# The last sum of a row made by accumulating DMA transfers inside SBUF instead of identity matmuls

## The diff under test

The twelve identity matmuls and the four copies out of PSUM that made x1 are gone. In their place POOL issues four DMA transfers per row, SBUF to SBUF, that add their source to x: the two halves (eight images, 512 KB) of the matrix part, and then, each when the transfer of the matrix part of its half has landed, the two halves of the scalar part. POOL waits for that landing in its own queue, ahead of its other work of the turn. Whoever read x1 after the copies (the store, the second statistics, ln_x1) waits for the second transfer of each half, and so does VectorE ahead of `inp`, which overwrites the source of the scalar part. The first matmuls of the turn no longer wait for copies out of PSUM.

```diff
 @block.sync
                     if has_last(r):
-                        sp.wait_ge(x1_copied, NGRP * r)
-                        sp.sem_inc(sync_step, 1)
+                        for h in range(2):
+                            sp.wait_ge(x1_ready[h], 16 * r)
+                            sp.sem_inc(sync_step, 1)
                         sp.dma_start(x1_rows[bass.ds(r - 1, 1)]...
...
 @block.tensor
-                    if has_last(r):
-                        for g in range(4):
-                            if g < 2:
-                                pe.wait_ge(squares, square_at(r - 1, "scalar_coef", g))
-                            else:
-                                pe.wait_ge(x1_copied, NGRP * (r - 1) + g - 1)
-                            pe.wait_ge(chain, chain_at(r - 1, "scalar_part", g // 2))
-                            add_up(g % 2, g, x_of(m, -1), PAS[(m + 1) % 2], VV).then_inc(x1_sums, 1)
-
                     def bx(g):
                         if g >= 2:
                             pe.wait_ge(chain, chain_at(r, "inp", g - 2))
                         elif has_last(r):
-                            pe.wait_ge(x1_copied, NGRP * (r - 1) + g + 3)
+                            pe.wait_ge(squares, square_at(r - 1, "scalar_coef", g))
...
 @block.gpsimd
+                    if has_last(r):
+                        x_last = x_of(m, -1)
+                        for h in range(2):
+                            pool.wait_ge(chain, chain_at(r - 1, "matrix_part", h))
+                            pool.sem_inc(pool_step, 1)
+                            nc.gpsimd.dma_start(x_last[:, h * HB:(h + 1) * HB, :], PAS[(m + 1) % 2][:, h * HB:(h + 1) * HB, :],
+                                                accum_op=ALU.add).then_inc(part_added[h], 16)
+                        for h in range(2):
+                            pool.wait_ge(chain, chain_at(r - 1, "scalar_part", h))
+                            pool.wait_ge(part_added[h], 16 * r)
+                            pool.sem_inc(pool_step, 1)
+                            nc.gpsimd.dma_start(x_last[:, h * HB:(h + 1) * HB, :], VV[:, h * HB:(h + 1) * HB, :],
+                                                accum_op=ALU.add).then_inc(x1_ready[h], 16)
                     if has_chain(r):
                         pool.wait_ge(gate_read, NGRP * (r + 1))
...
 @block.scalar
                     def lnx(first):
 
+                        act.wait_ge(x1_ready[first // HB], 16 * r)
...
-                    if has_last(r):
-                        for g in range(NGRP):
-                            if g == 2:
-                                between()
-                            act.wait_ge(x1_sums, NGRP * (r - 1) + g + 1)
-                            nc.scalar.activation(four(x_of(m, -1), g), psA[g % 2][:, :, :], ACT.Identity).then_inc(x1_copied, 1)
-                    else:
-                        between()
+                    between()
...
 @block.vector
+                    if has_chain(r) and has_last(r):
+                        for h in range(2):
+                            v.wait_ge(x1_ready[h], 16 * r)
+
                     inp = lambda g: TT(four(VV, g), psA[g % 2][:, :, :], four(IG, g), M)
...
                     if has_last(r):
-                        v.wait_ge(x1_copied, NGRP * r)
                         if from_row(r, 2):
                             v.wait_ge(norm2_ready, r - 1)
                         for b in range(NB):
+                            if b % HB == 0:
+                                v.wait_ge(x1_ready[b // HB], 16 * r)
                             last = V.bn_stats(stats2[:, b, :], x_of(m, -1)[:, b, :])
```

More of the change, by code:

```diff
@@ L161, in metaformer @@
             n_sums = sem("n_sums")
-            x1_sums = sem("x1_sums")
-            x1_copied = sem("x1_copied")
+            part_added = [sem(f"matrix_part_added{h}") for h in range(2)]
+            x1_ready = [sem(f"x1_ready{h}") for h in range(2)]
+            pool_step = sem("pool_step")
             lnx_ready = sem("lnx_ready")
```

## The computation

```python
xn = _ln_c(x)
forget_gate = sigmoid(xn @ Wf + bf + 2.0)
input_gate = sigmoid(xn @ Wi + bi)
delta = softplus(xn @ Wd + bd) * 0.1
inp = delta * input_gate * (B * xn)          # B, A: complex, from an FFT of the 7x7 taps
def step(h, _):
    return forget_gate * (A * h) + inp, None # complex product, gates on real and imaginary parts
h, _ = jax.lax.scan(step, 0, None, length=16)
x1 = x + h
out = x1 + ffn(_ln_t(x1))
```

## Baseline

| | before |
|---|---|
| time, median of 3 executions | 9408.14 us (9401.59 to 9408.32) |
| the profiled execution: span | 9407.3 us |
| PE (TensorE) busy | 8394.6 us, 89% |
| DVE (VectorE) busy | 7386.8 us, 79% |
| ACT (ScalarE) busy | 6080.2 us, 65% |
| POOL (GpSimd) busy | 3711.3 us, 39% |
| identity matmuls that start from prod_a, 128x512 | 3072 of 642 ns |
| share of DMA time, hardware queue | 21.8% |

### One profiled run, no edit

How to read it: one execution, slowest core, us unless ns; L and a number is a source line. 1 busy time by engine, 2 the same in 40 slices (tenths; PEclk the granted TensorE clock), 3 DMA queues, 4 the chain that set the end, 5 groups by cost and what they waited for, 6 DMA issues and landing times. The chain is left out here.

```text
span 9407.3 us, 120271 instructions
## 1 busy us (share of the span) xinstructions
PE 8394.6 (89%) x29198; PEld 4477.4 (48%) x29198; DVE 7386.8 (79%) x13300; ACT 6080.2 (65%) x12788; POOL 3711.3 (39%) x6789
## 2 busy tenths in 40 slices
PE   7889888889888889888888888898888887999998
PEld 3444444444444444444444444444444444888887
DVE  6888888888888888888888888888888886666665
ACT  5666666666666666666666666666666665555554
POOL 3444444444444544444444444444454442000000
PEclk9999999999999999999999999999999998999999
DMA  1111111111111111111111111111111111788887
GB/s 31 38 38 35 36 35 36 38 38 33 38 33 38 38 38 33 38 33 38 38 38 34 38 33 38 38 38 34 38 33 38 38 38 38 181 203 203 201 199 168
DMA packets 901434, 562.57 MB, mean 60 GB/s; under 512 B 68304, under 2 KB 884304, under 8 KB 884304
## 3 DMA queue, kind: packets, MB, share of 16 engines
q1 hardware_dynamic: 900688, 554.61, 21.8%
HBM read 283.94 MB, written 270.53 MB: 59 GB/s over the span
## 5 line engine op out<-in xcount | busy, mean ns | idle before, releaser
L328 PE MATMUL ps_gate<-gate_w,xn_t 128*128 128x384 f32 x4096 | 1882.8, 542 | 0.0
L269 PE MATMUL ps_add<-prod_a,ident 128*128 128x512 f32 x3072 | 1714.5, 642 | 4.0 <-DVE inp_vec L715 4.0
L414 POOL TENSOR_TENSOR forget_prod<-forget 128x1024 f32<-128x1024 f32 x128 | 395.9, 3093 | 2205.3 <-ACT soft L502 2205.3
L534 ACT ACTIVATE xn<-x_row,nmr_x,rstd_x 128x128 f32<-128x128 f32 x2048 | 826.7, 481 | 542.2 <-POOL nmr_x L406 542.2
L269 PE MATMUL ps_add<-prod_b,ident 128*128 128x512 f32 x2048 | 1155.3, 648 | 0.0
L342 PE MATMUL ps_turn<-ident,xn 128*128 128x128 f32 x2048 | 421.5, 343 | 665.1 <-ACT xn L534 662.7
L269 PEld LDWEIGHTS ps_add<-prod_a,ident 128*128 128x128 f32 x3072 | 608.3, 211 | 557.5 <-issue 523.1
L541 ACT ACTIVATE ln_x<-x_row,nmr_x,rstd_x 128x128 f32<-128x128 f32 x2048 | 817.1, 499 | 1.6 <-POOL nmr_x L406 1.6
L342 PEld LDWEIGHTS ps_turn<-ident,xn 128*128 128x128 f32 x2048 | 327.6, 180 | 1020.7 <-ACT xn L534 770.0
L1100 ACT ACTIVATE y_t<-ps_z,vec 128x256 f32<-128x256 f32 x1056 | 499.4, 473 | 456.8 <-PE ps_z L1034 456.8
L715 DVE TENSOR_TENSOR inp_vec<-ps_add,in_gate 128x512 f32<-128x512 f32 x512 | 340.0, 683 | 568.3 <-PE ps_add L269 568.3
(11 more groups left out here) (179 smaller groups left out, 18488.5 us busy)
## 6 DMA issues: line engine op xcount, KB each, us to landing
x_block<-x_dram SPq DMA_DIRECT2D x264, 512.0 KB, 5.8
x_row<-in_x_dram SPq DMA_DIRECT2D x256, 512.0 KB, 5.3
x_dram<-x_row SPq DMA_DIRECT2D x128, 1024.0 KB, 3.9
out_dram<-out_half SPq DMA_DIRECT2D x1024, 128.0 KB, 3.1
dft_row<-in_dft_dram SPq DMA_DIRECT2D x128, 64.0 KB, 5.1
norm_block<-norm_dram SPq DMA_DIRECT2D x132, 16.0 KB, 3.9
norm_dram<-rstd_x SPq DMA_DIRECT2D x128, 8.0 KB, 1.4
norm_dram<-nmr_x SPq DMA_DIRECT2D x128, 8.0 KB, 1.4
```

The source lines that it names most:

```text
L269: last = nc.tensor.matmul(psA[bank][:, :, :], ident[:, :], four(t, g), start=t is terms[0], stop=t is terms[-1])
L328: last = nc.tensor.matmul(psG[:, b, 0:3 * C], XNT[:, 4 * g + b, :], wg[:, :], start=False, stop=True)
L414: return TT(dst[:, :, :], FG[:, :, 0:H], FG[:, :, H:C], op)
L534: last = nc.scalar.activation(XN[:, b, :], x_of(m, 1)[:, b, :], ACT.Identity, bias=nmr1[:, b:b + 1], scale=rstd1[:, b:b + 1])
```

## Expected

The prediction took a loop through POOL, not TensorE, to bound the row of some 61.4 us. POOL 1.5 to 2 us late grows to about 3 us per row, times 128: 390 us, so 9800 us, range 9360 to 10300.

## On the chip

Slower: a run takes 3.6% more time than it did.

The changed kernel takes 9741.34 us (median of 3 executions, 9737.55 to 9746.72) against 9408.14 us: the ratio is 1.036, 95% interval 1.034 to 1.037. That is 333 us more, 2.60 us for each of the 128 rows.

A forecast was written before the change was run, and what follows sets the result against it.

The forecast's parts named there:

- The landing: Accumulating transfers in POOL's queue ahead of forget_prod: each lands in 5.3 us, taken from a load of the same 512 KB.
- The lateness: POOL ahead of forget_prod: free near 3019.5 to 3020 with two issues, against a start at 3018.13, so 1.5 to 2 us late.
- the prediction's sum: POOL's wait for landing: last matrix_part ends at about 3013.3, a 5.3 us landing frees POOL at 3018.6, two issues follow.
- 1.5 to 2 us into 3 per row: POOL's delay grows beside VectorE's block, some returns; about 3 us per row, times 128 rows, 390 us.
- the step that said how: forget_sum, pushed into VectorE's softplus block: its rest moves little until gain is done, 4 to 5 us later; statistics follow.
- the other side: Faster kernel, chance 0.21: accumulations land within 3 to 3.5 us, POOL free before 3018, softplus's 0.9 us kept per row: 9300 us.

## Looking back

### Why the prediction was right, and where it was not

**The main cause.** The changed kernel takes 9741 us against 9408 because POOL, which issues the accumulating transfers, stands waiting for the second half of the matrix part to land ahead of forget_prod and forget_sum, its product and sum of the forget gates. forget_sum is late, and runs beside VectorE's softplus (two additions), ahead of which it had been done before. With only the last accumulation issued behind forget_sum, all transfers kept, the kernel took 9447 us: 295 of the 333 us were gone, though the DMA traffic in the rows' stage (70 against 68 GB/s) and TensorE's lower clock (0.87 against 0.86) were as in the changed kernel. With no transfer at all but POOL held by 1.5 us of repeated work, it took 9672 us against 9420 without the hold: 252 us from the hold alone.

**The transfers' price and POOL's lateness.** The prediction took 5.3 us for landing from a load of the same size, and had POOL reach forget_prod 1.5 to 2 us late. The landing was right: 5.1 us. The lateness was a little too small: forget_prod starts 2.03 us later in the row whose timeline was read (6.90 against 4.87 us behind the start of the last scalar part) and 2.38 in the mean of the rows (7.25 against 4.87). In that row POOL's wait ended 6.33 us behind that start, where the prediction's sum has 5.3, but only one issue stood behind it and not two, so that two errors partly cancel. forget_sum is only 1.64 us later in the mean (9.57 against 7.93), because forget_prod, which began beside VectorE's long products before and no longer does, takes 2.68 us instead of 3.11. The Trainium skill ("DMA: Bandwidth & Descriptors", section "Anatomy of one DMA — SWDGE (gpsimd) path") fits a transfer issued by GpSimd by 2.0 us and its bytes at 436 GB/s, which would be an estimate of 3.2 us for 512 KB; the accumulating transfers here took 5.1 from issue to landing.

**The delay grows on the way.** The prediction turned 1.5 to 2 us into 3 per row; 2.60 came. That POOL would collide with VectorE was right, and the step that said how was half wrong, so that the size is in part luck. It had the rest of POOL's forget_sum stand almost still until VectorE's gain, the product behind softplus, was done, 4 to 5 us. In the trace it is the other way round: forget_sum, which began first, takes 2.64 us, and VectorE's softplus is the one that waits, 4.56 us in the mean instead of 2.39. What stands still on POOL are the first statistics behind it: in that row the third of them takes 3.52 us beside softplus and gain, where it took 0.24 before. All of VectorE's block ends later, and POOL's statistics, which run under it, with it: the last of them, and so the normalisation factors of the next row, is ready 2.99 us later. With softplus made to wait until forget_sum and the first four statistics were done, the changed kernel took 9563 us: over half of the loss, 179 us, comes from these overlaps, and 155 us stay with a POOL that is as late as in the changed kernel. The Trainium skill ("SBUF — State Buffer", section "Who interferes with whom") says that a VectorE instruction with two SBUF inputs contends with a GpSimd instruction that reads SBUF, and that the issue order decides who blocks; both directions are in this trace, softplus behind forget_sum (4.25 us for 2.38) and a statistic beside gain (1.09 us for 0.22).

**What the removal is worth.** The prediction held that most of the removed matmuls were worth nothing, which is right, and gave for the other side up to 0.9 us per row from a softplus that starts sooner, because two copies of x1 ahead of it are gone, 9300 us. That was too much. With the accumulations left out and nothing in their place softplus did start 0.97 us sooner, and the kernel took 9420 us against 9407, no gain. Two things ate it. POOL's first statistics, which were done ahead of softplus, now lie under it, and the normalisation is ready 1.0 us later. And putting softplus back behind them brought the normalisation back (20.74 us behind the start of the last scalar part, 20.78 before the change) but gave only 23 us, 9397: the last of the row's four `inp`, from which VectorE's chain runs on, stayed at 29.8 us, since the way to it from the normalisation, through TensorE's transposes and sum, took 9.08 us instead of 8.10. The traces of both kernels show what differed: in the mean of the rows its full clock was back 28.1 us behind the start of the last scalar part, against 27.1 with softplus left where it was, though the transposes began 1.05 us sooner.

**TensorE's clock** was no cause of the loss. The granted clock in the rows' stage fell from 0.94 to 0.86, and with the sum left out it was 0.87 at about the time of before (9420 us).

**What stays open.** The hold alone explains 252 us; 69 more separate it from the changed kernel. forget_sum starts at the same place in both, 9.57 against 9.56 us, but softplus lasts 4.56 us against 4.15. The rows of the two traces, taken one by one, show two parts. In 41 of 109 rows of the changed kernel POOL's wait ends late, forget_sum starts at 10.18 us instead of 9.22, and the last `inp` at 33.16 instead of 32.01; with the hold 18 of 110 rows are late. And in the other rows forget_sum itself lasts 2.65 us against 2.34, and softplus 4.23 against 4.07. forget_sum lasts 2.65 us also where softplus was made to wait and nothing of it lay beside, so it is not softplus that stretches it. By an estimate from these rows the late ones, 38% against 16% of the rows and 1.15 us each, make some 31 of the 69 us, and the rest lies in the other rows. Why the transfers land late in some rows, and whether their traffic or POOL's issuing of them stretches forget_sum, was not tried.

### What to carry to other kernels

Before work is moved to DMA, ask which engine issues it and what stands behind the wait in that engine's queue: here POOL issued the accumulating transfers, and although it is busy for only 43% of the span, one wait for landing in its queue, with the issue behind it, cost 2.3 us per row. Sums and copies that ended no wait were worth nothing when removed (9420 against 9407 us), though their engine was busy for 89% of the span. A shift of 1.5 us on one engine can cost the row more than 1.5 us, 2.0 here with POOL held and no transfer; look for work that was just finished in time, before another engine's work began.

### What was not expected

TensorE's slow stretch had no fixed length. The transposes that follow its pause ran at the lower of its two levels, 1.2 GHz (0.50), in the kernel before, after 4.80 us of idleness, and in the kernel without the accumulations, after 12.40. The kernel before, then the kernel without the accumulations (length; busy of PE, PEld, DVE, ACT, POOL; granted TensorE clock; DMA share; GB/s):

```profile
3035.50:3040.50 5.00, 4.96 (x11) 2.79 (x12) 2.79 (x14) 3.95 (x11) 2.98 (x10) 0.50 0.00 0
3040.50:3042.00 1.50, 1.50 (x6) 0.77 (x5) 0.30 (x1) 1.03 (x3) 1.27 (x6) 0.66 0.02 5
3042.00:3050.00 8.00, 8.00 (x28) 3.71 (x27) 4.28 (x5) 5.32 (x13) 2.68 (x8) 1.00 0.00 0
```
```profile
3037.60:3040.20 2.60, 2.60 (x6) 1.58 (x7) 0.30 (x2) 2.57 (x8) 0.46 (x2) 0.50 0.00 0
3040.20:3041.50 1.30, 1.30 (x3) 0.55 (x2) 0.00 (x0) 1.30 (x4) 1.06 (x4) 0.61 0.00 0
3041.60:3049.00 7.40, 7.40 (x29) 3.59 (x28) 5.04 (x6) 4.69 (x10) 6.17 (x15) 1.00 0.00 0
```

In the first the full 2.4 GHz (1.00) is back some 6 us behind the first transpose, at 3035.55, in the second some 4 us behind it, at 3037.60, though the pause was longer; in the mean of 114 rows of each trace it is 5.4 and 3.5 us. Counted from the start of the last scalar part the full clock is back at about 28 and 27 us. So a normalisation that comes a microsecond later lost nothing here, and one that comes a microsecond sooner, with softplus made to wait, gained almost nothing: there the full clock is back 5.5 us behind the first transpose. What sets that moment no run here shows.
